# A graph layer with gathered rows: the second pass's message made once and summed by fp32 matmuls

**Profiler page.** How to read it: one execution, slowest core, us unless ns; L and a number is a source line. 1 busy time by engine, 2 the same in 40 slices (tenths; PEclk the granted TensorE clock), 3 DMA queues, 4 the chain that set the end, 5 groups by cost and what they waited for, 6 DMA issues and landing times.

```text
span 2148.3 us, 38365 instructions
## 1 busy us (share of the span) xinstructions
PE 1851.2 (86%) x9090; PEld 1514.6 (71%) x9090; DVE 1514.2 (70%) x3743; ACT 1285.6 (60%) x2640; POOL 1597.7 (74%) x1695
## 2 busy tenths in 40 slices
PE   5988888888888888888878899899899899899997
PEld 4866666666766766666767777777778777777775
DVE  5666666666666666666666777877777877777886
ACT  6766666565565566565555565655655665665664
POOL 7777777777777777777577777777777777777774
PEclk9999999999999999999999999999999999999998
DMA  8999999999999999999787777777777777777773
GB/s 262 350 319 317 307 303 322 307 300 318 308 310 311 311 304 319 313 307 309 233 267 237 221 229 226 231 231 220 232 230 225 230 228 230 224 229 229 229 227 99
DMA packets 349113, 569.44 MB, mean 265 GB/s; under 512 B 48328, under 2 KB 214212, under 8 KB 349044
## 3 DMA queue, kind: packets, MB, share of 16 engines
q1 hardware_dynamic: 268858, 349.78, 50.8%
q0 software_dynamic: 79824, 218.08, 32.6%
q10 hardware_dynamic: 362, 0.85, 0.1%
HBM read 500.59 MB, written 67.94 MB: 265 GB/s over the span
## 4 chain that ended last, share of the span: by engine, by line
POOL 53%; issue 19%; DMA 11%; PE 10%; DVE 4%; ACT 1%; DVEq 1%; ACTq 0%; POOLq 0%
POOL m_all L682 53%; DMA m_all<-in_x,src_p 6%; DMA m_all<-y_scratch,src_u 4%; PE bank L1141 3%; PE bank L1215 2%; PE bank L1174 1%; PE bank L1112 1%; PE bank L1257 1%; DVE bank L1560 1%; DVE m_all L1537 1%; PE bank L1049 1%; ACT m_all L858 1%; PE bank L1123 1%; DVEq L1493 1%; DVE m_lo L1566 0%
## 5 line engine op out<-in xcount | busy, mean ns | idle before, releaser
L682 POOL DMA_INDIRECT m_all<-y_scratch,src_u x831 | 790.3, 951 | 256.0 <-issue 238.3
L682 POOL DMA_INDIRECT m_all<-in_x,src_p x816 | 780.5, 957 | 248.6 <-issue 240.4
L1141 PE MATMUL bank<-m_all,sel 128*128 128x257 f32 x1632 | 443.7, 395 | 148.6 <-ACT m_all L858 147.7
L1215 PE MATMUL bank<-w1m_sb,e_all 128*128 128x256 f32 x2040 | 509.9, 390 | 2.5 <-DVE m_all L1680 2.5
L858 ACT ACTIVATE m_all<-m_all 128x512 f32<-128x512 f32 x415 | 261.1, 629 | 386.2 <-DVE m_all L1537 385.2
L1141 PEld LDWEIGHTS bank<-m_all,sel 128*128 128x128 f32 x1632 | 291.6, 191 | 251.6 <-issue 125.9
L1537 DVE TENSOR_TENSOR m_all<-bank,m_all 128x512 f32<-128x512 f32 x415 | 285.1, 688 | 250.1 <-DMA m_all<-in_x,src_p 236.1
L910 ACT ACTIVATE m_hi<-bank 128x512 fp32r<-128x512 f32 x412 | 245.7, 596 | 312.2 <-DVE bank L1560 310.5
L1560 DVE TENSOR_TENSOR bank<-bank,m_all 128x512 f32<-128x512 f32 x415 | 288.7, 696 | 185.8 <-DMA m_all<-y_scratch,src_u 134.7
L1215 PEld LDWEIGHTS bank<-w1m_sb,e_all 128*128 128x128 f32 x2040 | 378.8, 196 | 45.4 <-DVE m_all L1680 2.9
L1257 PE MATMUL bank<-m_lo,sel 128*128 128x256 f32 x824 | 264.1, 344 | 93.1 <-DVE sel L1457 78.2
(11 more groups left out here) (200 smaller groups left out, 1976.5 us busy)
## 6 DMA issues: line engine op xcount, KB each, us to landing
e_all<-in_edge SPq DMA_DIRECT2D x416, 256.0 KB
e_all<-in_edgeT SPq DMA_DIRECT2D x204, 256.0 KB
ez<-in_edgeT SPq DMA_DIRECT2D x103, 384.0 KB, 4.8
z_scratch<-zc SPq DMA_DIRECT2D x103, 384.0 KB, 5.9
e_all<-z_scratch SPq DMA_DIRECT2D x103, 256.0 KB
m_all<-y_scratch,src_u POOLq DMA_INDIRECT x831, 3.7
e_all<-z_scratch SPq DMA_DIRECT2D x103, 128.0 KB
m_all<-in_x,src_p POOLq DMA_INDIRECT x816, 5.4
```

The costliest lines, as they stand in the source:

```text
L682: pool.indirect_dma_start(out=m_sb[n % ROUND][:, t, :], out_offset=None, in_=table, in_offset=bass.IndirectOffsetOnAxis(ap=sources(g, u), ...
L1141: return pe.matmul(psum[:, 0:D + 1], selection[:, u, :].bitcast(F32), m_all[:, slot, u % 2, 0:D + 1], start=(u == 0), stop=(u == TILES - 1 ...
L1215: last = pe.matmul(z_bank(s)[:, t * D:(t + 1) * D], eT_sb[s % ERING][:, k, t * P:(t + 1) * P], w1m_sb[:, k, :], start=(k == 0), stop=(k == ...
```

**Old kernel.**

| what | value |
|---|---|
| device time, median of three runs | 2148.4 us |
| the profiled execution | 2150.15 us, its span 2148.3 us |
| PE busy | 1851.2 us (86%) |
| PEld busy | 1514.6 us (71%) |
| DVE busy | 1514.2 us (70%) |
| ACT busy | 1285.6 us (60%) |
| POOL busy | 1597.7 us (74%) |
| chain that ended last | POOL 53%, issue 19%, DMA 11%, PE 10%, DVE 4% |
| last gather of the second pass, start and end | 2116.22 us, 2117.17 us |
| gathers of the second pass, issue to landing | 3.7 us (median) |
| last addition of gathered rows (VectorE), start | 2123.91 us |

**Reference program.**

```python
# x: 6250 x 256, src and dst: 106250 (sorted by dst), edge_attr: 106250 x 256, all fp32
def _L0_gnn_ref(...):                        # the first pass
    msg = jax.nn.relu(x[src] + edge_attr)
    agg = jax.ops.segment_sum(msg, dst, num_segments=x.shape[0])
    ...
def _L1_gnn_ref(...):                        # the second pass
    h = node_embeddings[src] + edge_embeddings
    h = jax.nn.gelu(h @ W1m + b1m, approximate=False)
    messages = h @ W2m + b2m
    agg = jax.ops.segment_sum(messages, dst, num_segments=n)
    deg = jax.ops.segment_sum(jnp.ones((dst.shape[0], 1), node_embeddings.dtype), dst, num_segments=n)
    agg = agg / jnp.maximum(deg, 1.0)
    u = jax.nn.gelu(agg @ W1u + b1u, approximate=False) @ W2u + b2u
    return _layer_norm(node_embeddings + u, gamma, beta)

x = _layernorm(x + _L0_gnn_ref(...), axis=-1)
x = _layernorm(x + _L1_gnn_ref(...), axis=-1)
```

**Modification.**

`m_hi` and `m_lo`, four SBUF tiles each, go; eight fp32 tiles `message` take their place. ScalarE applies Gelu once, from the PSUM bank into `message`. VectorE's subtraction `low_part` goes. TensorE sums each tile by one fp32 matmul with the selection (read as fp32) as the stationary side. Who wants a bank again now waits for the Gelu (`act_made`), not for the subtraction (`act_low`), and a message tile is used again eight pairs later. The branch for inputs of a general form has its waits written with a base, without other changes.

```diff
@@ -28,6 +28,7 @@
...
 ZBANKS = 4
+MESSAGES = 8
 EPS = 1e-5
@@ -227,7 +228,7 @@
...
             w1T_sb, w2T_sb = sb_first("w1T_sb", [P, KD, D]), sb_first("w2T_sb", [P, KD, D])
-        m_hi, m_lo = ([sb(f"{n}{j}", [P, 2 * D], F32R) for j in range(ZBANKS)] for n in ("m_hi", "m_lo"))
+        message = [sb(f"message{j}", [P, 2 * D]) for j in range(MESSAGES)]
@@ -366,7 +367,7 @@
...
         last_in, half_added, half_made = map(sem, ("last_in", "half_added", "half_made"))
-        added, act_made, act_high, act_low, z_made = map(sem, ("added", "act_made", "act_high", "act_low", "z_made"))
+        added, act_made, z_made = map(sem, ("added", "act_made", "z_made"))
         sel_made, pair_summed, sum_copied, sum_turned, acc_done = map(
@@ -877,12 +878,12 @@
...
-            def put_z(i, s, taken):
+            def put_z(i, s, taken, base):
...
                 if not (known(i) and ROUND * i + s < ZBANKS):
-                    act.wait_ge(taken, ROUND * i + s - ZBANKS + 1)
-                lo = D if s % PAIRS == 2 and not (taken is act_low and early(i, s)) else tile_of(i, s) * D
+                    act.wait_ge(taken, base + ROUND * i + s - ZBANKS + 1)
+                lo = D if s % PAIRS == 2 and not (taken is act_made and early(i, s)) else tile_of(i, s) * D
                 if s % PAIRS == 2 and lo:
@@ -900,15 +901,14 @@
...
                     act.wait_ge(early_summed, (ROUND * i + s - M) // PAIRS * 3 + 3 * EARLY + s % PAIRS + 1)
-                if s % PAIRS == 3 and not (known(i) and ROUND * i + s < ZBANKS):
-                    act.wait_ge(pair_summed, M + ROUND * i + s - ZBANKS + 1)
-                z, hi = (a[:, tile_of(i, s) * D:2 * D] for a in (z_bank(s), m_hi[s % ZBANKS]))
+                if s % PAIRS == 3 and not (known(i) and ROUND * i + s < MESSAGES):
+                    act.wait_ge(pair_summed, M + ROUND * i + s - MESSAGES + 1)
                 if whole_message(i, s):
                     t = tile_of(i, s)
-                    act.activation(m_sb[s][:, t:2, :], z.rearrange("p (t d) -> p t d", d=D), ACT.Gelu).then_inc(act_made, 1)
+                    act.activation(m_sb[s][:, t:2, :], z_bank(s)[:, t * D:2 * D].rearrange("p (t d) -> p t d", d=D), ACT.Gelu
+                                   ).then_inc(act_made, 1)
                     return
-                act.activation(hi, z, ACT.Gelu).then_inc(act_high, 1)
-                act.activation(z, z, ACT.Gelu).then_inc(act_made, 1)
+                act.activation(message[s % MESSAGES][:], z_bank(s)[:], ACT.Gelu).then_inc(act_made, 1)
@@ -944,13 +944,13 @@
...
                     if j == 1 and not early(i, s):
-                        put_z(i, s + 1, act_low)
+                        put_z(i, s + 1, act_made, M)
                     gelu(i, s)
                     if j == 1 and not early(i, s):
-                        put_z(i, s + 2, act_low)
+                        put_z(i, s + 2, act_made, M)
                     ahead = divmod(ROUND * i + s + 2, ROUND) if known(i) else (i, s)
                     if early(*ahead) and ROUND * i + s + 2 < M:
-                        put_z(*ahead, act_low)
+                        put_z(*ahead, act_made, M)
                 for k in early_at(i, s - 1):
@@ -972,7 +972,7 @@
...
                 for j in range(2, PAIRS):
-                    put_z(i, PAIRS * q + j, gen_added)
+                    put_z(i, PAIRS * q + j, gen_added, 0)
                 for j in range(PAIRS):
@@ -1205,11 +1205,11 @@
...
-            def product(i, s, taken):
+            def product(i, s, taken, base):
...
                 if not (known(i) and ROUND * i + s < ZBANKS):
-                    pe.wait_ge(taken, ROUND * i + s - ZBANKS + 1)
+                    pe.wait_ge(taken, base + ROUND * i + s - ZBANKS + 1)
                 for t in range(tile_of(i, s), 2 if s % PAIRS < 2 else 1):
@@ -1233,10 +1233,8 @@
...
                     pe.wait_ge(half_made, 2)
-                elif whole_message(i, s):
+                else:
                     pe.wait_ge(act_made, M + ROUND * i + s + 1)
-                else:
-                    pe.wait_ge(act_low, ROUND * i + s + 1)
                 if j % 2 == 0:
@@ -1248,15 +1246,9 @@
...
                         pe.wait_ge(act_made, 2 * M)
-                    if whole_message(i, s):
-                        last = pe.matmul(bank[q % 2][:, 0:D], sel[q % 2][:, u, :].bitcast(F32),
-                                         m_sb[s][:, t, :],
-                                         start=(u == 1), stop=(u == TILES - 1), skip_group_check=True)
-                        continue
-                    for part in (m_lo, m_hi):
-                        last = pe.matmul(bank[q % 2][:, 0:D], sel[q % 2][:, u, :], part[s % ZBANKS][:, t * D:(t + 1) * D],
-                                         start=(u == 2 * j + tile_of(i, s) and j == 0 and part is m_lo), stop=(u == TILES - 1 and part is m_hi),
-                                         skip_group_check=True)
+                    values = m_sb[s][:, t, :] if whole_message(i, s) else message[s % MESSAGES][:, t * D:(t + 1) * D]
+                    last = pe.matmul(bank[q % 2][:, 0:D], sel[q % 2][:, u, :].bitcast(F32), values,
+                                     start=(j == 0 and t == tile_of(i, s)), stop=(u == TILES - 1), skip_group_check=True)
                 if j == 3:
@@ -1294,7 +1286,7 @@
...
                 if j < 3 and (not known(i) or i * ROUND + s < M) and not early(i, s):
-                    product(i, s, act_low)
+                    product(i, s, act_made, M)
                 for k in early_at(i, s):
@@ -1312,7 +1304,7 @@
...
                 for j in range(3):
-                    product(i, PAIRS * q + j, gen_added)
+                    product(i, PAIRS * q + j, gen_added, 0)
                 pe.wait_ge(act_made, M + ROUND * i + PAIRS * (q + 1))
@@ -1558,12 +1550,6 @@
...
                 dve.tensor_tensor(z if in_place else m, z, m, ALU.add).then_inc(done, 1)
-
-            def low_part(i, s):
-                dve.wait_ge(act_high, ROUND * i + s + 1)
-                dve.wait_ge(act_made, M + ROUND * i + s + 1)
-                lo, z, hi = (a[:, tile_of(i, s) * D:2 * D] for a in (m_lo[s % ZBANKS], z_bank(s), m_hi[s % ZBANKS]))
-                dve.tensor_tensor(lo, z, hi.bitcast(F32), ALU.subtract).then_inc(act_low, 1)
@@ -1830,9 +1816,6 @@
...
                     add_rows(i, s, True, added)
-                earlier = (i, s - 1) if s else (i - 1, ROUND - 1)
-                if not known(i) or 0 <= ROUND * earlier[0] + earlier[1] < M - PAIRS:
-                    low_part(*earlier)
                 if selects:
```

**Outcome.** New time over old: 1.004, so close to no change.

The changed kernel takes 2156.69 us, the median of eight runs (2154.23 to 2158.54), against 2148.41 us for the kernel before. The ratio is 1.004, with a 95% interval of 1.0029 to 1.0051: slower by 0.4%, some 8 us.

What follows compares the result with a forecast made beforehand. The prediction took GpSimd's row gathers to bound the second pass, so freed engine time becomes idle and only the end gains: 2148.4 - 2.9 = 2145.5 us, range 2141.5 to 2149.5 us.

Steps and rivals of the forecast that it cites:

- The step that failed: TensorE's tile sums: four fp32r matmuls 0.47 us, twelve fp32 ones 2.63 us, so a gain of 0.016 us a tile, some 13 us.
- The prediction's first step: Second pass: GpSimd's row gathers bound it, one each 1.25 us, about 831 making 1039 us, untouched by the change.
- The relief of ScalarE and VectorE: Second Gelu (244 us of ScalarE) and subtraction (281 us of VectorE) go, becoming idle time off the path during the gathers.
- The gain at the end: After the last gather: without subtraction and second Gelu the lag of up to 3 us mostly goes; 2.9 us taken off.
- the lag that was forecast: At the end: last rows there near 2121, last addition at 2123.91 because VectorE and TensorE are behind; up to 3 us.
- The other side as it was named: Last 50 us: TensorE granted a lower clock more often, end about 5 us longer, 2153 us; slower by over 0.2%: chance 0.07.

**Why the prediction was wrong.**

**The main cause.** The change is slower because one fp32 matmul costs TensorE more than the two fp32r matmuls that it replaces: 0.43 us a tile against 0.24 us, by the starts of successive instructions. TensorE had about 10% idle time in the second pass, and the change uses all of it: from 1600 to 1800 us it is busy 200.00 us of 200, and was 179.67. It now needs 10.14 us for a group of eight tiles whose rows GpSimd gathers in 10.0 us, falls 10 us behind by the last groups, and ends the kernel 8 us later. With two fp32r matmuls a tile put back into the changed kernel (both of the one rounded message, the low part left out), and its single Gelu, its missing subtraction, its new waits and its eight message tiles all kept, the time was 2144.43 us (0.9993 of before), and TensorE was idle 82 us of 800 again.

**The step that failed.** The prediction said that on TensorE the change was a small gain, 0.016 us a tile and 13 us in all. It took the chain's "PE bank L1252 x12", 2.63 us, for twelve tiles of the fp32 sum, 0.219 us each. They are twelve records of six matmuls. The page before could have told it: the fp32 products of L1215 stand there with x2040, and the code makes 1020 of them (ten a group in 102 groups), while the fp32r sums of L1257 stand with x824 for 824 tiles. So the term is +0.2 us a tile and not -0.016: 824 x 0.2 = 165 us more at the spacing of back-to-back matmuls, or 412 pairs x 0.33 = 136 us by the medians of 0.57 and 0.90 us a pair, which hold the start of each spell of sums. The Trainium skill has the rule, in "FP8 and Floating Point Precision", section "TensorE Precision Notes": true fp32 takes four passes through the array. This case's trace agrees roughly, with 0.43 us for an fp32 matmul of 256 columns and 0.12 us for an fp32r one, 3.6 times as much.

**Where that work went.** It made the kernel only 8 us longer, since most of it fell into room that was there. From 1200 to 2000 us there are 319 pairs, so the new work is 319 x 0.33 = 105 us by the medians and 638 x 0.2 = 128 us by the spacing. TensorE had waited 73 us there by the profile, or 84 us counted from start to start (my own count), and now waits for nothing. The granted clock rose from 0.97 to 1.00, now that the engine has no gaps, which by the rows is at most 0.0275 x 800 = 22 us of full-speed work (the four stretches of 200 us before had 0.97, 0.97, 0.97 and 0.98). Of 105 to 128 us that leaves between nothing and 22 us, an estimate, and the lag in fact grows by 10 us.

**The gathers bound the pass.** The prediction's first step, that GpSimd's gathers set the time of the second pass, was true of the kernel before and no longer of the changed one. The gathers went on at 1.25 us each and the last one was out at 2115.72 us, a little earlier than before. But TensorE already needed about 9 of the 10 us of a group, and the prediction treated it as an engine with room to spare because it took its work to shrink.

**The relief of ScalarE and VectorE.** The prediction took 281 us of subtraction off VectorE and 244 us of Gelu off ScalarE; the busy times fell by 239 and 207 us. In steady state that gave nothing, as forecast. The gain at the end, up to 3 us, is seen in one trace: with cheap sums the last addition starts at 2118.09 us instead of 2123.91. That is more than the lag that was forecast, because the prediction counted the 3.7 us of landing from the last gather's end (2117.17, so 2121), and they run from its start (2116.22, so about 2120). The time of the kernel with cheap sums, 2144.43 us against a forecast of 2145.5, fits, but the interval of its ratio to the kernel before, 0.9983 to 1.0003, does not tell it from no change; so the gain itself is not shown. With TensorE overloaded the rest of the change is worth more: the kernel before, with only its two fp32r matmuls replaced by one fp32 matmul, took 1.0133 of its time, and the changed kernel takes 1.004. The two also differ in message tiles and waits, so how much of this is the relief is open.

**The other side as it was named.** The forecast had the slower case come from a lower granted clock in the last 50 us, 2153 us, with a chance of 0.07. The kernel did become slower, but not by that: from 2060 to 2140 us the changed kernel has a clock of 1.00 throughout. A lower clock did show elsewhere. With fp32 sums up to the last 20 pairs and cheap fp32r ones in 16 of these (2153.52 us), TensorE has gaps near 2110 us and a clock of 0.72 from 2110 to 2120 us, and there the lag of 11 to 12 us was not made up.

**All through the pass or only at the end.** The sums of all but the last four pairs changed their form. With fp32 sums only in the last 16 of these pairs the kernel took 0.9997 of the time before, with them only ahead of those 16 it took 1.0028, against 0.9993 with none and 1.004 with all. So of the 10 us between none and all, about 7.5 us are the lag that builds up over the pass, and 1 to 3 us are the dearer sums at the end, which by themselves are within the noise of the intervals. An order of waits or the ring of message tiles as the cause is excluded, since all these kernels share them.

**What to carry to other kernels.**

Before a matmul's time is taken from a row, count: divide the records of its line by the matmuls that the code issues there, and do the same for the form that it would replace. An engine that is off the chain at 90% busy is the next bound: sum its work over one period of the pipeline and compare that with the period of the engine that bounds it, here 10.14 us against 10.0 us. An overload of 1% did not show here as a stall of the gathers, only as a lag that the last groups pay. And count in the trace how often an edit took hold: here a condition meant for 28 pairs reached 16.

**What the runs showed of the hardware.**

At a granted clock of 1.00 an fp32 matmul with a 128 x 128 stationary side and 256 columns stands as two records, 0.215 us apart, and took 0.43 us; the same in fp32r is one record, 0.12 us. That is a factor of 3.6, so a split into two fp32r matmuls is the cheaper way on TensorE, though it costs ScalarE and VectorE 593 and 681 ns more for two tiles. The granted clock averaged 1.00 from 1200 to 2000 us in the kernels with fp32 sums, whose TensorE waited for 10 us of 800 or not at all; 0.97 with two fp32r matmuls a tile and waits of 73 to 82 us; and 0.92 to 0.94 by stretches of 200 us with one fp32r matmul a tile and waits of 129 us. So part of what a lighter TensorE gained in these kernels was given back as a slower clock, which cost nothing here because the gathers set the pace: one matmul a tile took 2144.06 us and two took 2144.43.
